# Attention fronts in a chain of four small transformer models: q split in two steps, lengths first, V masked later, some stack copies shared by two engines

**Profile.** The page is one execution under the profiler, slowest core; times in us unless marked ns, Lnnn a source line. Parts: engine busy times, 40 slices in busy tenths (PEclk is TensorE's granted clock), DMA queues, the critical chain, the costliest instruction groups (busy, mean ns, idle before and its releaser), DMA issues. The chain is left out here.

```text
span 321.3 us, 5135 instructions; the slowest of 8 cores (313.6 to 321.3 us)
## 1 busy us (share of the span) xinstructions
PE 255.9 (80%) x1773; PEld 156.1 (49%) x1773; DVE 161.4 (50%) x571; ACT 134.7 (42%) x280; POOL 45.2 (14%) x112
## 2 busy tenths in 40 slices
PE   4669977798987898668978567968798589869996
PEld 2325544354554674334435334535453245347885
DVE  7697336962425945778363443444932393232111
ACT  5425733375335273314823112115382258254442
POOL 7201102110330110101034000120100110000000
PEclk9999999799997999987999987995999899999999
DMA  6398001400001400040000010001400100000000
GB/s 141 62 348 257 2 2 47 135 3 1 23 3 42 141 3 0 21 137 0 4 0 0 2 26 0 1 2 41 139 3 0 27 0 3 0 1 2 0 0 18
DMA packets 10209, 13.15 MB, mean 41 GB/s; under 512 B 1104, under 2 KB 7368, under 8 KB 10056
## 3 DMA queue, kind: packets, MB, share of 16 engines
q1 hardware_dynamic: 10184, 12.82, 13.7%
HBM read 10.27 MB, written 0.13 MB: 32 GB/s over the span
## 5 line engine op out<-in xcount | busy, mean ns | idle before, releaser
L1382 ACT ACTIVATE P<-ST 128x512 f32<-128x512 f32 (+1 forms) x96 | 52.3, 579 | 15.1 <-PE ST L1105 11.3
L924 PE MATMUL SA<-max_pick,identb 128*128 128x512 bf16 x154 | 40.2, 391 | 0.0
L1821 DVE TENSOR_REDUCE NEG<-SA 128x2 f32<-128x512 f32 x48 | 30.2, 684 | 10.7 <-PE SA L1059 10.7
L1059 PE MATMUL SA<-PK,PQ 128*128 128x256 bf16 (+1 forms) x96 | 19.8, 310 | 11.8 <-DVE NEG L1821 4.6
L1142 PE MATMUL W<-P,V 128*32 128x256 f32 (+1 forms) x384 | 24.9, 376 | 3.2 <-ACT P L1382 3.1
L1817 DVE CUSTOM_DVE_ANT_0 HB<-SA,mask_q 128x256 f32<-128x256 f32 x64 | 23.1, 420 | 4.8 <-PE SA L1059 4.2
L1505 POOL TENSOR_TENSOR RS<-MV,minus_half 128x2 f32<-128x2 f32 x15 | 10.6, 708 | 104.2 <-DVE MV L1653 104.2
L1829 DVE RECIPROCAL RC<-W 128x8 f32<-128x8 f32 x24 | 5.0, 208 | 39.9 <-PE W L1125 39.9
L1362 ACT ACTIVATE PQ<-W,ones_row 64x512 bf16<-64x512 f32 x24 | 16.4, 682 | 19.0 <-PE W L1004 18.8
L1388 ACT ACTIVATE MT<-W 128x256 bf16<-128x256 bf16 x24 | 8.7, 383 | 32.5 <-PE W L1116 32.4
L1264 PE MATMUL ST<-XT,EXPERT 128*128 128x256 f32 x64 | 19.5, 392 | 2.8 <-ACT HB L1443 2.0
(11 more groups left out here) (248 smaller groups left out, 437.3 us busy)
## 6 DMA issues: line engine op xcount, KB each, us to landing
EXPERT<-in_expert_mats SPq DMA_DIRECT2D x8, 512.0 KB, 5.2
ROW<-in_rows SPq DMA_DIRECT2D x1, 1796.0 KB
SQ<-Q SPq DMA_DIRECT2D x36, 32.0 KB
MAT<-in_mats SPq DMA_DIRECT2D x2, 512.0 KB, 5.4
MAT<-in_mats SPq DMA_DIRECT2D x1, 768.0 KB, 8.6
MAT<-in_mats SPq DMA_DIRECT2D x1, 704.0 KB, 5.5
SK<-K SPq DMA_DIRECT2D x18, 32.0 KB
MAT<-in_mats SPq DMA_DIRECT2D x1, 516.0 KB, 10.2
```

What stands on the lines that cost most here:

```text
L924: pe.matmul(SA[0][:, :], identb[:, :], max_pick[:, :, :].rearrange("p j c -> p (j c)"), start=True, stop=True)
L1059: last = pe.matmul(bank[:, at:at + n_keys], query[:, qt * 128:(qt + 1) * 128], key[:, 0:n_keys], start=True, stop=st.mask != "causal", ski ...
L1382: act.activation(P[:, *probs(st.g, st.k, 0, used)], ST[n % EXP_BANKS][:, 0:used], ACT.Exp, scale=ATTN_SCALE).then_inc(sem["prob"], 1)
L1821: ins = dve.tensor_reduce(dst, tile, AX.X, ALU.max)
```

**Starting point.**

| | before |
|---|---|
| median of 3 runs | 323.21 us (322.67 to 325.04) |
| profiled execution, its own time | 323.11 us |
| its span, slowest core (spans of the cores) | 321.3 us (313.6 to 321.3) |
| busy PE | 255.9 us (80%) |
| busy DVE | 161.4 us (50%) |
| busy ACT | 134.7 us (42%) |
| chain that ended last: PE, issue, DVE, ACT | 20%, 9%, 7%, 2% of the span |

**Task.**

```python
# L0: a0, a1 (mask 0 and 1); L3: a4, a5 (no mask)
q, k, v = heads(xq @ wq + bq), heads(xkv @ wk + bk), heads(xkv @ wv + bv)
out = softmax(where(mask == 0, -inf, q @ k.T / sqrt(8))) @ v @ wo + bo
# L1: a2 (causal, on itself), a3 (on the context), m = any(x != 0, axis=-1)
Q, K, V = einsum(x, Wq) * m, einsum(kv, Wk) * m, einsum(kv, Wv) * m
energy = Q @ K.T
lengths = sum(energy[:, :, 0, :] != 0, axis=-1)          # per head
energy = where(cols >= lengths, -inf, energy)
out = softmax(energy / sqrt(8)) @ V * m
```

**Patch.** The step `queries` keeps the projection and the first part of q; the other two parts become the step `low`. In attentions with lengths the lengths matmul follows `low` and goes ahead of V's projection (a2) and of the q stacks; `no_keys` follows the maxima of the eighth head (m1/3). In a3 the test for non-zero rows becomes a step of its own, the q projection stands ahead of its matmul, `low` stands behind the masking of k, and V is masked with the rest of the keys. In a1 and a5 (neither own keys nor lengths) the odd half of each q stack is copied by VectorE. A wait for a bank can now be for two semaphores.

```diff
-    "queries": [("PE", 0.6), ("ACT", 0.45), ("DVE", 1.3)],
+    "queries": [("PE", 0.6), ("ACT", 0.45)], "low": [("DVE", 1.3)], "nonzero": [("DVE", 0.5)],
...
         add("queries", f"{n}q", needs, attn=n, q_from="XT", w=w, bias=bias, lengths=lengths, mask=mask)
+        add("low", f"{n}ql", [f"{n}q"], attn=n, bias=bias, lengths=lengths)
         if with_keys:
+            follows[f"{n}k"] = f"{n}ql"
             keys_and_values(n, *with_keys)
         ready = [f"{n}k"]
         if n == MASKED_KEYS:
-            add("mask_keys", f"{n}x", ["m1", f"{n}k", f"{n}w"], attn=n)
+            add("mask_keys", f"{n}x", ["m1", f"{n}k"], attn=n)
             ready = [f"{n}x"]
         if lengths:
-            add("lengths", f"{n}l", [f"{n}q", *ready], attn=n)
+            add("lengths", f"{n}l", [f"{n}ql", *ready], attn=n)
             add("no_keys", f"{n}z", [f"{n}l"], attn=n)
+            follows[f"{n}z"] = f"{n}m1/3"
+            follows[f"{n}qs0"] = f"{n}l"
+            if with_keys:
+                follows[f"{n}w"] = f"{n}l"
             ready += [f"{n}l"]
         for g in range(PICKED_GROUPS):
-            add("stack", f"{n}qs{g}", [f"{n}q"] + [f"{n}qs{g - 1}"] * (g > 0), attn=n, g=g, of="q_picked", on="act",
-                lengths=False)
+            add("stack", f"{n}qs{g}", [f"{n}ql"] + [f"{n}qs{g - 1}"] * (g > 0), attn=n, g=g, of="q_picked",
+                on="act" if with_keys or lengths else "both", lengths=False)
...
-            add("mask_rest", f"{n}y", [f"{n}x", f"{n}ks1"], attn=n)
+            add("mask_rest", f"{n}y", [f"{n}x", f"{n}ks1", f"{n}w"], attn=n)
...
-    add("key_rows", "m1", ["y1"], attn="a3")
+    add("nonzero", "nz", ["y1"])
+    add("key_rows", "m1", ["nz"], attn="a3")
+    follows["m1"] = "a3q"
+    follows["a3q"] = "nz"
+    follows["a3ql"] = "a3x"
...
-                    for o in range(2):
+                    for o, what in ((0, "q_even"), (1, "q_odd"))[:1 if st.on == "both" else 2]:
                         half = slice(64 * o, 64 * o + 64)
-                        ins = act.activation(PQ[half, 2 * st.g:2 * st.g + 2, o, :],
-                                             w[half, :].rearrange("p (a t) -> p a t", a=2), ACT.Identity,
-                                             bias=ones_row[half, :])
-                    ins.then_inc(sem[f"{st.of}_by_act"], 1)
+                        act.activation(PQ[half, 2 * st.g:2 * st.g + 2, o, :],
+                                       w[half, :].rearrange("p (a t) -> p a t", a=2), ACT.Identity,
+                                       bias=ones_row[half, :]).then_inc(sem[what], 1)
...
+                    if st.on == "both":
+                        dve.tensor_scalar(PQ[64:128, 2 * st.g:2 * st.g + 2, 1, :],
+                                          wide(st.w)[64:128, :].rearrange("p (a t) -> p a t", a=2),
+                                          ones_row[64:128, :], None, ALU.add).then_inc(sem["q_odd_by_dve"], 1)
                         return
```

More of the change, by code:

```diff
@@ L105 @@
     "prebias": [("POOL", 0.75)],
-    "mask_bias": [("DVE", 0.45)], "rowmask": [("DVE", 0.5)], "key_rows": [("DVE", 0.25), ("PE", 0.25), ("DVE", 0.5)],
-    "mask_keys": [("DVE", 1.4)], "mask_rest": [("DVE", 1.8)],
-    "queries": [("PE", 0.6), ("ACT", 0.45), ("DVE", 1.3)],
+    "mask_bias": [("DVE", 0.45)], "rowmask": [("DVE", 0.5)], "key_rows": [("PE", 0.25), ("DVE", 0.5)],
+    "mask_keys": [("DVE", 0.6)], "mask_rest": [("DVE", 2.4)],
+    "queries": [("PE", 0.6), ("ACT", 0.45)], "low": [("DVE", 1.3)], "nonzero": [("DVE", 0.5)],
     "keys": [("PE", 0.6), ("ACT", 0.45), ("DVE", 1.3)],
@@ L150, in hops_of @@
         return [hops[0], ("ACT", 1.3)]
+    if kind == "stack" and p["on"] == "both":
+        return [hops[0], ("ACT", 0.65)]
     if kind == "negatives" and p["g"] >= PICKED_GROUPS:
@@ L200, in uses @@
     if kind == "key_rows":
-        return {"nonzero": 1, "key_rows": 1}, [("key_rows", 1)]
+        return {"key_rows": 1}, [("key_rows", 1)]
+    if kind == "nonzero":
+        return {"nonzero": 1}, []
     if kind == "mask_keys":
@@ L206, in uses @@
     if kind == "queries":
-        n = {"q_one": 1, "q_rest": 1, "q_two": 1, "q_three": 1}
+        return {"q_one": 1}, [("q_rest", 1)]
+    if kind == "low":
+        n = {"q_rest": 1, "q_two": 1, "q_three": 1}
         if p["lengths"]:
             n["q_first"] = 1
-        return n, [("q_rest", 1)]
+        return n, []
     if kind == "keys":
@@ L224, in uses @@
     if kind == "stack":
-        return {f"{p['of']}_by_{p['on']}": 1}, [(f"{p['of']}_by_{p['on']}", 1)]
+        if p["of"] == "q_picked":
+            return {"q_even": 1, "q_odd_by_dve" if p["on"] == "both" else "q_odd": 1}, \
+                   [(("q_even", "q_odd_by_dve") if p["on"] == "both" else "q_odd", 1)]
+        return {"k_picked": 1}, [("k_picked", 1)]
     if kind == "maxima":
@@ L622, in plan @@
             del open_banks[p["of"]]
-        if wide and wide[0][0].startswith("centred"):
+        if kind == "low":
+            del open_banks[needs[0]]
+        if kind == "queries":
             open_banks[name] = len(released)
-        released += [(what, base.get(what, 0) + k) for what, k in wide]
+        if wide and wide[0][0] == f"centred{s}":
+            open_banks[name] = len(released)
+        for what, k in wide:
+            released.append([(one, base.get(one, 0) + k) for one in ([what] if isinstance(what, str) else what)])
         steps.append(st)
@@ L845, in query_parts @@
                     what = QUERY_PARTS[part]
-                    sp.wait_ge(sem[what], by[f"{st.attn}q"].end[what])
+                    sp.wait_ge(sem[what], by[f"{st.attn}ql" if part else f"{st.attn}q"].end[what])
                     stack_dma(SQ, Q3[:, part, :], Q_BLOCKS[part], q_stacked)
@@ L906, in wide @@
                     if w >= 2:
-                        what, value = released[w - 2]
-                        pe.wait_ge(sem[what], value)
+                        for what, value in released[w - 2]:
+                            pe.wait_ge(sem[what], value)
                     return W[w % 2]
@@ L960, in key_rows @@
                 def key_rows(st):
-                    pe.wait_ge(sem["nonzero"], st.end["nonzero"])
+                    pe.wait_ge(sem["nonzero"], st.own["nonzero"])
                     bank = wide(st.w)
@@ L996, in stack @@
                     made = by[f"{st.attn}{'q' if q else 'k'}"]
+                    low = by[f"{st.attn}ql"] if q else made
                     pe.wait_ge(selects_q if q else selects_k, 1)
@@ L1001, in stack @@
                     for part in range(3):
-                        pe.wait_ge(sem[names[part]], made.end[names[part]])
+                        pe.wait_ge(sem[names[part]], (low if part else made).end[names[part]])
                         for i in range(2):
@@ L1014, in lengths @@
                 def lengths(st):
-                    pe.wait_ge(sem["q_first"], by[f"{st.attn}q"].end["q_first"])
+                    pe.wait_ge(sem["q_first"], by[f"{st.attn}ql"].end["q_first"])
                     pe.wait_ge(sem["k_whole"], by[f"{st.attn}k"].end["k_whole"])
@@ L1037, in maxima @@
                     if st.g < PICKED_GROUPS and k == 0:
[L1038 to L1041, removed]
+                        stacked = by[f"{st.attn}qs{st.g}"]
+                        odd = "q_odd_by_dve" if stacked.on == "both" else "q_odd"
+                        pe.wait_ge(sem["q_even"], stacked.end["q_even"])
+                        pe.wait_ge(sem[odd], stacked.end[odd])
+                        pe.wait_ge(sem["k_picked"], by[f"{st.attn}ks{st.g}"].end["k_picked"])
                     if st.g == PICKED_GROUPS and k == 0:
@@ L1352, in stack @@
                 def stack(st):
-                    if st.on != "act":
+                    if st.on == "dve":
                         return
@@ L1701, in rowmask, with nonzero, key_rows @@
                     dve.tensor_scalar(M0[:, :], AM[:, :], 0.0, None, ALU.not_equal).then_inc(sem["rowmask"], 1)
-                def key_rows(st):
+                def nonzero(st):
                     own(st, "turned")
                     dve.tensor_scalar(XNZ[:, :], XT[0][:, :], 0.0, None, ALU.not_equal).then_inc(sem["nonzero"], 1)
+                def key_rows(st):
                     w = wide(st.w)
@@ L1718, in mask_keys @@
                                       ALU.mult).then_inc(sem["keys_masked"], 1)
[L1719 to L1723, removed]
                 def mask_rest(st):
@@ L1732, in mask_rest, with low_parts @@
                                           ALU.mult).then_inc(sem["rest_masked"], 1)
-                def low_parts(st, whole, rest, parts, names):
+                    dve.wait_ge(sem["v_ready"], by[f"{st.attn}w"].end["v_ready"])
+                    for t in range(TT):
+                        v = V[K_SET[st.attn]][:, t, 0:V_COLS].rearrange("p (h d) -> p h d", d=HD + 1)[:, :, 0:HD]
+                        ins = dve.tensor_scalar(v, v, M1[:, t:t + 1], None, ALU.mult)
```

(28 more changed lines are left out.)

**Outcome.** Slower: a run takes 1.7% more time than it did.

The changed kernel takes 329.02 us (median of 4 runs, 328.24 to 329.18); the kernel before takes 322.94 us (4 runs). The ratio is 1.0172, 95% interval 1.0139 to 1.0204: slower by 1.7%, where 319.4 us had been forecast and 322.8 us was the upper bound. The profiled execution's slowest core has a span of 327.2 us (cores 321.7 to 327.2).

What follows compares the result with a forecast made beforehand. The prediction took a serial chain of small operations before each attention's first score, then VectorE's maxima, to set the pace. Gains of 1.8 (a3), 1.2 (a2) and 0.8 us (a1, a5) sum to 3.8: 323.2 to 319.4 us, range 316.8 to 322.8.

Steps and rivals of the forecast that it cites:

- The order of all engines is made anew by the planner: Whole kernel: a greedy planner reorders all engines, which can give or take a microsecond or two outside the changed fronts.
- a2, 1.2 us from the lengths matmul going first: Front of a2: lengths matmul takes the bank V's matmul waited for; about half of 2.45 us comes back, 1.2 us.
- a3, scores 2.3 us earlier, 1.8 us net: Front of a3: lengths row about 1 us earlier, scores 2.3 us earlier; V masking among maxima costs 0.48 us; net 1.8.
- a1 and a5, 0.4 us each: Q stacks of a1 and a5: VectorE takes one copy, saving 0.69 us; second stack partly costs; 0.4 us each, 0.8 in all.
- The way to be slower that I named: VectorE's maxima chain gets four copies (2.8 us) and V masking (0.5), a2/a3 scores unmoved: 326.5 us; slower by over 1%: 0.07.

**Why the prediction was wrong.**

The main cause of the 6.1 us: the planner, run anew, put two steps of the other stream (the queries and the key-value product of a linear attention) between the end of a2 and the input of a3. That hand-over took 8.33 us instead of 3.63. With those two steps moved out of it and all the rest of the change in place, the hand-over took 3.30 us and the kernel 324.49 us against 329.02.

- *The order of all engines is made anew by the planner, "which can give or take a microsecond or two elsewhere".* This is the step that failed. It treated the other stream's new places as noise around a sum for the main chain. With the change the hand-over got 4.7 us longer and a3 4.7 us, and the decoder, which found that work done, 5.8 us shorter (4.1 at the same granted clock). The kernel before, with the new places alone and no changed step, had a hand-over of 7.67 us, so the places make it long and not the steps. That kernel took 324.55 us, though, only 1.5 us more than before: on the slowest core the places alone do not explain the 6.1 us. On the mean span of the cores they made 2.5 us, the changed steps with the other stream's steps put back 1.8, and both together 5.2.
- *Inside the hand-over* VectorE's normalisation waited 2.07 us behind an operation that waited for TensorE: its factor was ready at 128.09 us, it began at 130.16, and VectorE was idle for 1.32 us in between. The Trainium skill, page "TensorE: Matmul & The Clock Gate", section "Architectural detail: the array is 16× 32×32, not 1× 128×128", states that ScalarE and VectorE work strictly first in, first out. The trace agrees with that rule: the engine stood idle with a later operation ready. Then the transposes waited 3.1 us behind ten filler matmuls (nothing uses their results; they are there to keep TensorE's clock up), which no longer fell into TensorE's idle time and ran at the lower clock.
- *a2, 1.2 us from the lengths matmul going first.* The mechanism was right: with the other stream's steps where they had been, a2 took 28.53 us instead of 30.12, 1.6 us less. In the change as made another step took the slot that was freed, a projection of the other stream, and a2 got 0.6 us longer (30.71); it stayed so (30.7) in both runs that moved other steps back and left this projection there.
- *a3, scores 2.3 us earlier, 1.8 us net.* Mis-sized. The scores start 0.6 us earlier (9.66 us after the input instead of 10.24): the lengths row, forecast 1 us earlier, came 0.3 us later, and the key stack followed it 1.4 us sooner. Hardly any of it arrives: in the run with the other stream's steps back, k's projection ahead of V's in a0 and a4, and the stack copies of a1 and a5 on ScalarE again, a3 took 35.1 us (35.07 to 35.16) on the four cores where its granted clock was 0.90, and 35.2 to 35.3 us before on the four at the same clock. The rest of a3's new length is the other stream's: its projection held a PSUM bank, and the first group's transposes, ready at 149.73 us, started at 154.36. With the later steps of that stream back in place, a3 took 33.70 us and the decoder 41.62 instead of 34.41, and the kernel, with the long hand-over, was as slow as the change (ratio to before 1.0156, 1.0041 to 1.027, against 1.0172): within that interval these two cancel.
- *a1 and a5, 0.4 us each.* About right for a5 (27.8 to 27.9 us before, 27.4 to 27.6 after, on the six cores of each at a granted clock of 0.94; the two cores at 0.82 after took 28.8), wrong for a1, which got 0.64 us longer on cores at the same clock of 1.00 (29.54 to 30.18). I carried idle time of VectorE, 1.01 us ahead of a maximum, from a5 to a1, where VectorE copies the key stacks too and has hardly any. With the copies back on ScalarE a1 took 29.59 us.
- *a0 was not in the sum at all.* Keys now follow the step that splits q, so the planner put V's projection ahead of k's: a0 took 1.2 us more, and with k first again 44.39 us after 45.52. The granted clock in a0 went the same way (0.88 to 1.00 by core before, 0.85 to 0.89 with the change, 0.88 to 1.00 with k first again), so how much of it is clock is not shown.
- *The way to be slower that I named* (VectorE's copies and V's masking in the chain of maxima, 326.5 us) was not the one: in a held order, taking the copies away and putting k first again was worth 1.9 us together by the medians (324.46 to 322.57) and 1.3 by the ratios to before (1.0015 and 0.9974). The two intervals overlap, but a0 and a1 are shorter by 1.1 and 0.6 us in the trace. What V's masking among the maxima costs was not run by itself.

How the hand-over's 4.7 us divide: on core 3 the normalisation ends 1.7 us later after the residual, the transposes start 2.9 us later behind it, and they take 0.2 us longer. Much of this is clock. In the kernel before with the new places alone, the hand-over took 5.56 us on the two cores that kept a granted clock of 1.00 in it and 8.25 to 8.40 on the four at 0.59 to 0.60, so about 1.9 us came with the order and up to 2.8 more with the clock. The changed kernel had no core at 1.00 there, and no run took the fillers out.

The decoder's medians of 40.16 us before, 42.44 with the other stream's steps put back, and 39.72 with k first and the copies back as well, are not three orders but three mixes of clock: at a granted clock of 1.00 the decoder took 38.4 to 38.5 us in all three, and three, one and four cores were at it. Why more cores fall to the lower clock in one run than in another stays open.

**What to carry to other kernels.**

Where a planner orders several streams, a change of one step's durations or dependences is a change of all the others' places: before its gain is summed, print the new order and look at what now stands between the last instruction of one stage and the first of the next, on every engine. Hold the order of the rest fixed when a local change is to be judged; here the new fronts of a2 and a3 were worth 0.9 us in a held order, and the whole change cost 6.1 us in a new one. Compare a stretch between two kernels on cores with the same granted clock; medians over cores mix the clock in. A copy moved to another engine should be costed at each place it occurs, with that engine's idle time there.

**What the runs showed of the hardware.**

Fillers meant to keep TensorE's clock up cost here both by their place and by their length when they came late. In the hand-over of the kernel before, the granted clock was 1.00 and ten fillers took 2.32 us; in the kernel after, TensorE stood idle for 3.01 us, the mean granted clock over the hand-over was 0.60, and the same ten took 4.47 us, the lower of its two levels (1.2 GHz for 2.4). An idle gap of that length did not bring the lower clock every time: in the kernel before with the other stream's steps in their new places, two cores had the same 3.01 us of idle time ahead of the product, kept a granted clock of 1.00 over the hand-over, and on one of them, core 7, the ten fillers again took 2.32 us. What decided between the cores no run shows. The windows of the hand-over on core 3, first the kernel before: stretch and length in us, busy time and instructions of PE, PEld, DVE, ACT and POOL, then granted clock, DMA share and GB/s.

```profile
125.60:129.20 3.60, 3.49 (x18) 1.99 (x18) 2.73 (x11) 0.73 (x2) 1.32 (x2) 1.00 0.00 0
```

The same of the kernel after:

```profile
126.10:134.50 8.40, 5.92 (x16) 2.78 (x16) 2.80 (x11) 0.42 (x1) 2.17 (x3) 0.60 0.00 0
```

And core 7 of the kernel before with the new places:

```profile
123.74:129.31 5.57, 3.09 (x16) 1.71 (x16) 2.81 (x11) 0.42 (x2) 2.00 (x3) 1.00 0.00 0
```

The Trainium skill, page "TensorE: Matmul & The Clock Gate", section "Wait — 56ns, not 53.3ns?", gives 426.7 ns from start to start for a matmul of 512 columns at the lower level and 215.7 at the higher; the fillers' weight loads in the trace start 0.43 us apart, which agrees.
